# Output stores of 768 columns instead of 384, and six row slots instead of four

**Trace summary.** The page is one execution under the profiler, slowest core; times in us unless marked ns, Lnnn a source line. Parts: engine busy times, 40 slices in busy tenths (PEclk is TensorE's granted clock), DMA queues, the critical chain, the costliest instruction groups (busy, mean ns, idle before and its releaser), DMA issues. The chain is left out here.

```text
span 2876.7 us, 48238 instructions
## 1 busy us (share of the span) xinstructions
PE 2679.3 (93%) x17373; PEld 1687.1 (59%) x17373; DVE 2280.2 (79%) x3132; ACT 1674.0 (58%) x1883; POOL 524.7 (18%) x342
## 2 busy tenths in 40 slices
PE   6876999999999999999999998799998699999994
PEld 6775444444444444444444444476665599999993
DVE  6653899998999989999999998466766587778864
ACT  4554888887888878888888886344442122222222
POOL 2332011111011111111111111112234122211210
PEclk9998999999999999999999999898997799999995
DMA  6896231431523314224224110754332322322218
GB/s 240 298 294 229 55 89 43 91 75 23 109 57 76 89 44 98 68 51 87 69 55 89 43 43 25 244 182 124 113 110 66 98 77 77 90 79 74 76 39 265
DMA packets 185439, 298.77 MB, mean 104 GB/s; under 512 B 21080, under 2 KB 156448, under 8 KB 181088
## 3 DMA queue, kind: packets, MB, share of 16 engines
q1 hardware_dynamic: 170591, 264.48, 33.9%
q0 software_dynamic: 8064, 21.54, 2.4%
q10 hardware_dynamic: 6528, 9.44, 0.9%
HBM read 166.95 MB, written 119.02 MB: 99 GB/s over the span
## 5 line engine op out<-in xcount | busy, mean ns | idle before, releaser
L751 ACT ACTIVATE aprobs<-ass 128x1440 f32<-128x1440 f32 (+1 forms) x960 | 1217.3, 1322 | 299.4 <-PE ass L811 296.0
L682 DVE TENSOR_TENSOR asums<-asums,aprobs 128x1920 f32<-128x1920 f32 (+1 forms) x400 | 875.9, 2244 | 57.7 <-ACT aprobs L751 57.6
L2387 ACT ACTIVATE erelu<-eph,eb 128x480 f32<-128x480 f32 x192 | 127.0, 661 | 431.9 <-PE eph L2496 425.2
L626 POOL TENSOR_TENSOR ao<-ao,arden 128x480 f32<-128x480 f32 (+1 forms) x40 | 108.0, 2700 | 1303.6 <-DVE arden L688 1303.6
L825 PE MATMUL aso<-aprobs,v_first 128*32 128x480 f32 (+1 forms) x2880 | 329.4, 560 | 0.0
L825 PE MATMUL aso<-aprobs,av 128*32 128x480 f32 (+1 forms) x2880 | 328.0, 558 | 0.0
L2509 PE MATMUL epy<-ew,ehid 128*120 128x256 f32 x2304 | 275.6, 280 | 0.2 <-DVE ehid L2399 0.2
L2509 PEld LDWEIGHTS epy<-ew,ehid 128*120 128x120 f32 x2304 | 271.2, 182 | 0.4 <-DVE ehid L2399 0.4
L2496 PE MATMUL eph<-ext,ew 128*128 128x480 f32 x1152 | 258.1, 383 | 6.8 <-issue 6.2
L2496 PEld LDWEIGHTS eph<-ext,ew 128*128 128x128 f32 x1152 | 216.6, 190 | 41.4 <-issue 6.6
L811 PE MATMUL ass<-q_first,k_first 128*128 128x480 f32 (+1 forms) x864 | 219.9, 386 | 21.3 <-issue 17.6
(11 more groups left out here) (207 smaller groups left out, 3157.9 us busy)
## 6 DMA issues: line engine op xcount, KB each, us to landing
ewhole<-w SPq DMA_DIRECT2D x16, 1024.0 KB, 6.5
slots<-fzeros SPq DMA_DIRECT2D x30, 396.0 KB, 5.2
ex<-slots SPq DMA_DIRECT2D x24, 495.0 KB, 5.0
cx<-x SPq DMA_DIRECT2D x12, 768.0 KB, 7.3
qh<-chi SPq DMA_DIRECT2D x24, 384.0 KB, 3.3
kh<-chi SPq DMA_DIRECT2D x24, 384.0 KB, 4.0
ql<-clo SPq DMA_DIRECT2D x24, 384.0 KB, 4.3
kl<-clo SPq DMA_DIRECT2D x24, 384.0 KB, 4.6
```

What stands on the lines that cost most here:

```text
L626: nc.gpsimd.tensor_tensor(o_sb[:, i, 0:w], o_sb[:, i, 0:w], rden[:, 0:w], ALU.mult).then_inc(scaled, 1)
L682: nc.vector.tensor_tensor(total, first, probs[:, slot:slot + HG, 0:w], ALU.add).then_inc(add_done, 1)
L751: nc.scalar.activation(probs[:, slot:slot + end - t, 0:w], ps_s[:, t % BANKS:t % BANKS + end - t, 0:w], ACT.Exp, scale=SCALE).then_inc(exp ...
L2387: nc.scalar.activation(relu[:, f % 2], ps_h[f % 4][:, 0:RW], ACT.Relu, bias=b1_sb[:, e, f:f + 1]).then_inc(relu_done, 1)
```

**Timings so far.**

| | us |
|---|---|
| median of 3 runs | 2876.44 (2869.53 to 2882.14) |
| the profiled execution | 2878.45, span 2876.7 |
| `combine`: first DMA issued (the identity) | 2806.83 |
| `combine`: first rows in use on VectorE | 2811.49 |
| `combine`: last load of rows issued | 2858.9 |
| `combine`: last store issued | 2873.68 |
| end of the span | 2876.7 |

**Task.**

```python
y_tok = ybuf[idx, pos_g] * (prb * kept)[:, None]
y = jnp.nan_to_num(y_tok.reshape(B, L, D), nan=0.0, posinf=10000.0, neginf=-10000.0)
t = t + y                       # t: (4, 2304, 256)
x = t.transpose(0, 2, 1).reshape(4, 256, 48, 48)
```

**Patch.** The image buffer `oimg` keeps two buffers, each now wide enough for two chunks (768 columns). ScalarE fills both halves and then issues one store for the pair: 12 stores of 768 KB instead of 24 of 384 KB, each row 3072 B instead of 1536 B. It waits for a buffer once per pair, for the store four chunks back. `orows` has six slots instead of four, so SyncE may have six loads outstanding, and VectorE's loop has four turns of six chunks instead of six turns of four.

```diff
-        SLOTS = 4
+        SLOTS = 6
         rows = sb("orows", [P, SLOTS, SUB, CH])
...
-        img = sb("oimg", [P, 2, KT, W])
+        img = sb("oimg", [P, 2, KT, 2 * W])
...
             for i in range(2):
-                sp.wait_ge(stored[i], 1 + CHUNKS // 2 * 16)
+                sp.wait_ge(stored[i], 1 + CHUNKS // 4 * 16)
...
                     n, i = b * NC + c, c % 2
-                    act.wait_ge(stored[i], 1 + (b * (NC // 2) + c // 2) * 16)
+                    at = n // 2 % 2
+                    if i == 0:
+                        act.wait_ge(stored[at], 1 + n // 4 * 16)
                     for k in range(KT):
                         act.wait_ge(tok_mm, 1 + KT + n * KT + k + 1)
-                        nc.scalar.activation(img[:, i, k], ps[i][k][:, 0:W], ACT.Identity).then_inc(img_done, 1)
-                    act.wait_ge(img_done, 1 + KT + (n + 1) * KT)
-                    act.dma_start(out[b:b + 1, :, c * W:(c + 1) * W].rearrange("a (k p) n -> p (a k) n", p=P), img[:, i]
-                                  ).then_inc(stored[i], 16)
+                        nc.scalar.activation(img[:, at, k, i * W:(i + 1) * W], ps[i][k][:, 0:W], ACT.Identity).then_inc(img_done, 1)
+                    if i == 1:
+                        act.wait_ge(img_done, 1 + KT + (n + 1) * KT)
+                        act.dma_start(out[b:b + 1, :, (c - 1) * W:(c + 1) * W].rearrange("a (k p) n -> p (a k) n", p=P), img[:, at]
+                                      ).then_inc(stored[at], 16)
```

**Forecast.** The prediction took the DMA engines to set the closing stage's pace. Packets 3, slots 0.5, idle time 2, less 2 given back, made about 4 us off the end: 2872 us, range 2864 to 2880 us.

**Outcome.** The edit hardly moved the run time (-0.41%).

The median fell from 2872.84 to 2860.4 us, over 19 runs of each kernel; the ratio is 0.9959, 95% interval 0.9949 to 0.9968. The forecast of 2872 us was counted from the median of three runs, 2876.44 us; over 19 runs the kernel before has 2872.84 us. So 3.6 us of the 11.6 us between forecast and result belong to that starting point, and the rest to the gain.

A forecast was written before the change was run, and what follows sets the result against it.

The forecast's parts named there:

- the idle time of the DMA engines: Middle of the closing stage: four chunks of image buffer instead of two should recover 2 us of the engines' idle time.
- The packets: Closing stage's stores: doubling packets from 1536 B to 3072 B takes 2 to 4 us out of 25.2 us per engine.
- The slots: Start of the closing stage: six slots put two more loads in flight, filling most of 0.8 us idle; counted as 0.5.
- The tail: End of the closing stage: later first store, about two more chunks left, longer last store; gives back about 2 us.
- The slow side: Closing stage: engines run dry while each pair is evicted, 1.4 us for each of 12; about 2893 us, chance 0.02.

**Why the prediction was wrong: the direction held, the size did not.**

**The main cause.** The closing stage became 12.9 us shorter (69.87 to 57.02 us) because four chunks instead of two may wait for their stores to land. With that part alone (four image buffers of one chunk, stores of 384 columns and four row slots as before) the stage took 55.97 us and the kernel 2858.5 us, and ScalarE's waits for stores fell from 37.8 to 0.8 us. Neither other part of the change did anything that could be measured. With six slots alone the kernel's ratio to before was 0.9995 (0.9982 to 1.0008). With the change's room and slots but stores of 384 columns the stage took 56.96 us, as long as with 768.

TensorE's granted clock differs between these traces too, but it does not go with the stage's length. The rows of the whole stage (length, busy time of PE, PEld, DVE, ACT, POOL, mean granted clock between its levels 0.50, 1.2 GHz, and 1.00, 2.4 GHz, DMA share, GB/s): before, after, the change with four slots, and six slots alone.

```profile
2806.83:2876.70 69.87, 33.45 (x144) 25.49 (x144) 30.64 (x72) 21.14 (x48) 0.00 (x0) 0.58 0.82 271
...
2807.98:2865.00 57.02, 27.48 (x144) 21.53 (x144) 30.63 (x72) 20.32 (x48) 0.00 (x0) 0.75 0.93 333
...
2800.14:2857.10 56.96, 32.15 (x144) 23.80 (x144) 30.64 (x72) 20.41 (x48) 0.00 (x0) 0.62 0.93 333
...
2799.71:2867.80 68.09, 32.35 (x144) 24.23 (x144) 30.63 (x72) 21.14 (x48) 0.00 (x0) 0.63 0.83 279
```

With nearly the same mean clock, 0.62 and 0.63, the stage took 56.96 us with the room and 68.09 us without it.

**What the prediction had right.** It placed the effect in the closing stage, named ScalarE's 37.8 us of waits for stores, and said that four chunks of buffer instead of two would win back idle time of the DMA engines. That the whole kernel stayed about the same (0.41%) says little for its account, since the stage is 2.4% of the span.

**The step that failed: the idle time of the DMA engines, put at 2 us to win in the middle and 2 us to lose in the tail.** The prediction held that the DMA engines set the stage's pace, and summed patches in which their share was below 1. Its measure, length times one minus the share, can be redone for the whole stage from the three stretches (up to the first store, on to the last load, the rest). Before, they had shares of 0.71, 0.91 and 0.62: 2.4, 4.0 and 6.6 us idle, 13.0 us in all. After, 0.84, 1.05 and 0.77 give 1.5, -1.5 and 4.0 us, 4.0 us in all (a share above 1 counts as negative). So 9.0 us of idle time came back, 5.5 us of it in the middle and 2.6 us in the tail. The rest, about 4 us, is that all packets together took less of each engine, 52.9 instead of 57.2 us, and most of that was the load packets (28.9 instead of 32.0 us), for which the prediction had no term.

The rate shows still more. The middle ran at 299 GB/s before and 378 after, 26% more, while the share rose by 15%. It became 14.2 us shorter, of which some 5 us is work that moved out of it: by rate times length it carried 13.2 MB before and 11.4 MB after, and 1.9 MB less is 4.9 us at 378 GB/s. A full engine's rate stood in the trace of before as well; here a stretch with loads alone, one around an eviction, and one of a microsecond in which loads and stores kept the engines full:

```profile
2809.00:2812.00 3.00, 0.00 (x0) 0.00 (x0) 0.51 (x2) 0.00 (x0) 0.00 (x0) 0.50 0.99 316
...
2838.30:2839.30 1.00, 1.00 (x7) 0.76 (x6) 0.00 (x0) 0.85 (x2) 0.00 (x0) 0.50 0.72 130
...
2841.40:2842.40 1.00, 0.00 (x0) 0.00 (x0) 1.00 (x3) 0.00 (x0) 0.00 (x0) 0.50 1.08 393
```

From the last to the second, the share falls by a third, from 1.08 to 0.72, and the rate by two thirds, from 393 to 130 GB/s. So a share of 0.7 can hide more lost time than it seems to. The rate has a limit of its own: loads alone at a share of 0.99 moved 316 GB/s, so only stretches with a like mix compare. The stage's 18.97 MB at 393 GB/s need 48.3 us. The first 2.1 us or so of the stage before moved next to nothing, and its last store took 3.0 us from issue to the end, 1.0 us of it for its own 0.39 MB at that rate; an estimate from these is 52 to 53 us at best, and the shortest stage here (four buffers of one chunk, six slots) took 54.31 us.

**The chain of waits had said it.** Of the chain that ended last before, between 2806 and 2877 us, 66.4% was the landing of stores and 15.6% the evictions that follow them:

```profile
by line: DMA out<-oimg 66.4%; ACT oimg L2627 15.6%; DMA orows<-results 5.3%; PE op L2643 2.2%; issue 1.8%; DVE otok L2577 1.4%; ACTq L2629 0.5%; SPq L2556 0.5%; DVEq L2577 0.3%; DVEq L2574 0.1%; DVEq L2580 0.1%; SPq L2558 0.0%; ACTq L2626 0
```

So store rounds, and not the DMA engines, set the pace. In the middle a buffer's round was about 4.6 us of landing and 0.9 us of eviction, two chunks a round (one through each buffer). Twelve such rounds are 66 us; in the trace they filled the 61.7 us from the first store to the end, since landings in the tail took only 2.5 to 3.9 us. The prediction named the wait but then summed small patches of idle time, instead of asking what a round would carry. After the change a round is 6.8 to 7.0 us of landing and 1.65 us of eviction and carries four chunks: 2.2 us a chunk instead of 2.75. For three buffers of one chunk the sum worked ahead of the run (55 to 60 us, by eight rounds and the head): the stage took 56.71 us.

**The packets: 2 to 4 us forecast, nothing at the end.** From 55 ns for a load packet of 1024 B and 66 ns for a store packet of 1536 B the prediction took it that a part of each packet's time is fixed. (These are the times by the 9216 and 6144 packets that carry rows; a line through the two would even give some 6 us.) The 3072 B packets took 24.0 us of each engine, the 1536 B packets 25.5 us in the otherwise equal kernel. These 1.5 us did not shorten the stage (57.02 and 56.96 us). The medians of the two kernels, 2860.4 and 2864.5 us, do not tell them apart: their ratios to before are 0.9959 (0.9949 to 0.9968) and 0.9964 (0.9950 to 0.9978).

The Trainium skill (Perfetto Trace Analysis, section DMA Optimizations) says that DMAs under 2 KB carry a significant overhead per transfer, and to batch them into larger ones. It speaks there of transfers, and each store here is 384 or 768 KB. Read of packets, the rule would have had the 3072 B packets carry a good part of the gain; the runs here do not bear that out, as the stage is the same with either.

**The slots: 0.5 us forecast, nothing shown.** The head was fuller: in the stretch from 5.2 to 8.2 us into the stage the DMA share rose from 0.73 to 0.98, but it was 0.89 in two traces with four slots as well (the change with four slots, and four single buffers). The loads were not what the stage before waited for: VectorE waited for loaded rows only twice, 5.3 of 5.9 us of it at the first chunk. Once the stores no longer hold the stage, slots may count: with four single buffers and four slots VectorE waited 13.0 us for loads, and the stage took 55.97 us against 54.31 us with six slots, in one trace of each. The kernels' medians, 2858.5 and 2858.1 us, do not show it.

**The tail: 2 us of loss forecast, none seen.** Two chunks more were left to store behind the last load, ten instead of eight, as forecast. The stretch took 17.27 us against 17.40, though it moved 5.1 MB instead of 4.0, because it ran at 296 GB/s instead of 227. Its rounds, too, were no longer held to two chunks. The last store did take longer from its issue to the end, 4.3 us (2860.72 to 2865.00) instead of 3.0 us (2873.68 to 2876.70).

**The slow side did not come.** It was that the engines would run dry while each pair is evicted, 1.4 us for each of 12 pairs. In the trace after, an eviction of a pair took 1.65 us, but the store of the other pair and the loads are in flight during an eviction, and the share in the middle is 1.05.

**Pairs may not be the best form of the room.** Four buffers of one chunk with six slots took 54.31 us in the stage, 2.7 us less than the two buffers of two chunks, in one trace of each. The kernels' ratios to before, 0.9954 (0.9938 to 0.9969) and 0.9959 (0.9949 to 0.9968), do not tell the two apart.

The Trainium skill (Perfetto Trace Analysis, section DMA Optimizations) also says that splitting transfers may let some start sooner. The traces agree: the first store left 8.3 us into the stage with single buffers and 9.6 us with pairs.

**What to carry to other kernels.**

Where a buffer is free again only when its store has landed, count rounds: landing plus refill, times the rounds that the number of buffers leaves. If that comes near the stage's length, one buffer more is worth trying before larger transfers or more input slots. It helps until something else sets the pace: with four single buffers the rounds come to 6 x 6.7 = 40 us (5.8 us of landing and 0.9 us of eviction each), less than the 48.3 us that the bytes need at the best rate, and the fourth buffer took only 0.7 us more off the stage (56.71 to 55.97 us, one trace each). Judge how full the DMA engines are by GB/s against the best microsecond of the same trace with a like mix of loads and stores, and not by the busy share alone.

**What was not expected of the hardware.**

The time of a load packet is no fixed price. The same 9744 packets of the load queue took 32 us of each engine in the kernel before, and 28.9, 28.3 and 28.4 us in the kernel after, with its pairs stored in two halves of 384 columns, and with four single buffers and four slots (50.0% of 57.85, 49.7% of 56.96, 50.8% of 55.97 us). They were quicker where the engines were kept full; why was not tried.

A store's median landing time rose with the room, from 4.3 us with two single buffers over 5.1 us with three to 5.8 us with four (all 384 KB stores, four slots), while the stage became shorter.
